# Slot codes and node numbers in a PSUM bank, and the edge MLP's transposes through one shared bank

**Trace summary.** The page is one execution under the profiler, slowest core; times in us unless marked ns, Lnnn a source line. Parts: engine busy times, 40 slices in busy tenths (PEclk is TensorE's granted clock), DMA queues, the critical chain, the costliest instruction groups (busy, mean ns, idle before and its releaser), DMA issues.

```text
span 1901.1 us, 29557 instructions
## 1 busy us (share of the span) xinstructions
PE 1499.2 (79%) x9642; PEld 1197.7 (63%) x9642; DVE 1164.7 (61%) x2838; ACT 868.2 (46%) x1984; POOL 1278.0 (67%) x1211
## 2 busy tenths in 40 slices
PE   3799865667746588888789888787877878799994
PEld 1466544555635476767577777576767777667772
DVE  6999870365857756666465656554444444488883
ACT  0244334456545344444343334345455444466662
POOL 6888774787878877775377777377655577775132
PEclk9899987689878899999799999887788777799997
DMA  1222223867756357777567766633333322233331
GB/s 46 55 64 63 67 68 99 246 180 209 202 144 177 100 134 182 170 181 167 153 170 203 195 192 185 163 115 103 106 106 106 106 78 79 61 128 130 117 114 45
DMA packets 446079, 247.61 MB, mean 130 GB/s; under 512 B 363261, under 2 KB 391228, under 8 KB 445780
## 3 DMA queue, kind: packets, MB, share of 16 engines
q1 hardware_dynamic: 408168, 214.47, 41.0%
q0 software_dynamic: 37760, 31.26, 6.9%
HBM read 155.46 MB, written 91.69 MB: 130 GB/s over the span
## 4 chain that ended last, share of the span: by engine, by line
PE 37%; POOL 26%; issue 11%; ACT 7%; DVE 1%; DMA 1%; POOLq 0%; ACTq 0%; SPq 0%; DVEq 0%
POOL p_xs L2363 13%; POOL p_cio L2354 12%; PE bank_e L1383 6%; PE bank_e L1236 6%; PE bank_fl L1372 4%; PE bank_d L1261 3%; PE bank_e L1248 3%; PE bank_d L1248 3%; PE bank_d L1272 3%; PE bank_e L1437 1%; PE bank_e L1518 1%; PE bank_e L1408 1%; PE bank_e L1421 1%; PE bank_d L1287 1%; PE bank_d L1417 1%
## 5 line engine op out<-in xcount | busy, mean ns | idle before, releaser
L2425 POOL DMA_INDIRECT out_dram<-p_res,out_u x198 | 200.8, 1014 | 163.4 <-SPq L1818 101.8
L2363 POOL DMA_INDIRECT p_xs<-table_x,p_code_x x196 | 197.7, 1009 | 141.6 <-PE bank_e L1236 60.3
L2354 POOL DMA_INDIRECT p_cio<-table_c,row_u x196 | 233.8, 1193 | 80.0 <-issue 59.5
L522 POOL DMA_INDIRECT p_own<-in_x_dram,p_dst_u x198 | 235.9, 1192 | 64.4 <-issue 59.7
L2363 POOL DMA_INDIRECT p_xs<-table_h,p_code_c x196 | 201.3, 1027 | 99.0 <-issue 59.5
L2363 POOL DMA_INDIRECT p_xs<-in_x_dram,src_u x196 | 203.5, 1038 | 59.7 <-issue 59.7
L620 PE MATMUL bank<-p_hot_hi,p_hot_lo 128*128 128x392 f16 x784 | 148.7, 339 | 21.3 <-DVE p_hot_hi L965 20.8
L620 PEld LDWEIGHTS bank<-p_hot_hi,p_hot_lo 128*128 128x128 f16 x784 | 75.5, 100 | 87.6 <-DVE p_hot_hi L965 35.5
L1261 PE MATMUL bank_d<-center,p_xT 128*128 128x128 f32 x784 | 115.7, 294 | 13.0 <-DVE p_hs L2029 7.5
L2016 DVE TENSOR_REDUCE p_var<-p_sq 128x8 f32<-128x512 f32 x98 | 67.1, 685 | 92.1 <-ACT p_sq L1601 91.7
L1261 PEld LDWEIGHTS bank_d<-center,p_xT 128*128 128x128 f32 x784 | 105.1, 205 | 27.8 <-issue 23.0
(11 more groups left out here) (372 smaller groups left out, 3750.3 us busy)
## 6 DMA issues: line engine op xcount, KB each, us to landing
p_seg<-seg_d SPq DMA_DIRECT2D x72, 512.0 KB
p_xin<-in_x_dram SPq DMA_DIRECT2D x97, 256.0 KB, 2.9
out_dram<-p_ot SPq DMA_DIRECT2D x97, 256.0 KB, 2.1
p_res<-in_edge_attr_dram SPq DMA_DIRECT2D x24, 512.0 KB
p_res<-dst_rows SPq DMA_DIRECT2D x24, 512.0 KB, 6.5
seg_d<-p_seg SPq DMA_DIRECT2D x24, 512.0 KB, 6.6
table_h<-p_res SPq DMA_DIRECT2D x48, 256.0 KB, 5.6
table_x<-p_res SPq DMA_DIRECT2D x48, 256.0 KB, 3.9
```

Source lines behind the costliest of these rows:

```text
L522: pool.indirect_dma_start(own[:, o % VO, t * D:(t + 1) * D], None, x, bass.IndirectOffsetOnAxis(ap=dst_u[:, n:n + 1], axis=0), bounds_chec ...
L2354: pool.indirect_dma_start(cio[:, n, :], None, table_c, bass.IndirectOffsetOnAxis(ap=row_u[:, n:n + 1], axis=0), bounds_check=last_c, oob_i ...
L2363: pool.indirect_dma_start(xs[:, g % VG, t * D:(t + 1) * D], None, table, bass.IndirectOffsetOnAxis(ap=rows[:, n:n + 1], axis=0), bounds_ch ...
L2425: pool.indirect_dma_start(out, bass.IndirectOffsetOnAxis(ap=out_u[:, n:n + 1], axis=0), res[:, n, :], None, bounds_check=last_node, oob_is ...
```

**Starting point.**

- time, median of 3: 1898.85 us (1898.49 to 1905.37)
- profiled execution: its time, its span: 1902.84 us, 1901.1 us
- busy: PE, DVE, ACT, POOL: 79%, 61%, 46%, 67% of the span
- chain that ended last, by engine: PE 37%, POOL 26%, issue 11%, ACT 7%
- chain, its largest lines: POOL `p_xs` L2363 13%, POOL `p_cio` L2354 12%
- mean granted TensorE clock: 0.887 of full speed

**Reference program.**

```python
def ssp(x): return jax.nn.softplus(x) - jnp.log(2.0)
# layer 0 (inv_out, inv_in: reciprocal roots of the degrees; mask: src != dst)
def layer(h, W, b):
    hs = h * inv_out
    agg = jax.ops.segment_sum(hs[src] * mask, dst, num_segments=N) + hs
    return jax.nn.leaky_relu((agg * inv_in) @ W + b, negative_slope=0.01)
h = jnp.maximum(_layernorm(x), 0.0)
x = x + layer(layer(h, W1, b1), W2, b2)
# layer 1
w = ssp(ssp(bf @ W1 + b1) @ W2 + b2)          # bf: (25000, 128), the edge MLP
m = node_h[src] * (w * edge_h)
h = segment_sum(m, dst) / max(cnt, 1)
x = x + ssp(ssp(h @ W3 + b3) @ W4 + b4)       # node_h: relu of the layer norm of x
```

**Patch.**

`lo_c` and `hi_c` are no longer SBUF tiles. Bank `fl`, which held the transposes of half of an octet's radial features, holds `dst_f` in its first 196 columns and, behind them, the two codes of up to two batches of octets. The three comparisons on VectorE (one for `seg`, two one-hot) read their broadcast operand from there. All transposes of the radial features go through bank `e0`, half an octet at a time, in the turns that the other transposes take; the second half stands behind the second MLP matmul of the octet before, and ScalarE copies it out after the dense steps of the first half of the beat. The semaphores of the old half in `fl` go.

```diff
--- before.py
+++ after.py
@@ -1105,8 +1105,6 @@
             code_c = sb("code_c", [P, T], U32)
             code_x = sb("code_x", [P, T], U32)
             ioe = sb("ioe", [P, T])
-            lo_c = sb("lo_c", [P, T])
-            hi_c = sb("hi_c", [P, T])
             cf = sb("cf", [P, 4, 6 * J])
             ci = sb("ci", [P, 2, 6 * J], I32)
             hot_lo = hots[:, 0:2 * J * P].rearrange("p (u t i) -> p u t i", t=J, i=P)
@@ -1172,7 +1170,7 @@
                 sem("s2_rk"), sem("s2_staged"), sem("s2_wld"), sem("s2_pace"), sem("s2_wsc"), sem("s2_back"))
             s_dve, s_act = sem("s2_dve"), sem("s2_act")
             S = {n: sem("s2_" + n) for n in (
-                "t", "tc", "et0", "ec0", "e1", "e1l", "w1", "e2", "e2l", "w2", "w", "seg", "hot", "ch", "iol", "io0", "io",
+                "t", "tc", "e1", "e1l", "w1", "e2", "e2l", "w2", "w", "seg", "hot", "ch", "iol", "io0", "io",
                 "cen", "sq", "var", "r0", "r1", "rs", "hs", "w1d", "rl", "h1", "w2d", "rl2", "rest", "h2", "o",
                 "codes", "ca", "ar", "wa", "ar0", "ar1", "ars", "y", "h", "flx", "flc", "odd", "sp", "agg", "yds", "z", "hd", "l", "lr",
                 "lk", "x1", "aggc", "cy0", "cy", "cw", "cr", "clk", "cx", "dc", "dsq", "dvar", "dr0", "dr1", "drs", "dm",
@@ -1191,6 +1189,12 @@
             def y_pairs(o):
 
                 return y[:, o % 2, 0:nt(o) // 2, 0:2 * D].rearrange("p q (t d) -> p q t d", d=D)
+
+            def code_at(part, first, n):
+
+                j = next(b for b in range(5) if first < BATCH_ENDS[b] * J)
+                at = T + 12 * J * (j % 2) + 6 * J * part + first - batch_start[j] * J
+                return fl[:, at:at + n]
 
             def cols(o):
 
@@ -1305,25 +1309,21 @@
                             elif 0 <= c - 3 < NBLK:
                                 dense_w2(c - 3)
 
-                    def step_et(o):
+                    def step_et(o, half):
                         n = nt(o)
-                        pe.wait_ge(s_er[o % 2], edge_loads(o))
-                        need(pe, S["ec0"], o)
-                        for t in range(4):
-                            last = pe.transpose(fl[:, t * P:(t + 1) * P], er[:, o % 2, t], ident[:])
-                        last.then_inc(S["et0"], 1)
-                        need(pe, S["tc"], turns[0])
-                        turns[0] += 1
-                        turned[("et", o)] = turns[0]
-                        for t in range(4, n):
-                            last = pe.transpose(e0[:, (t - 4) * P:(t - 3) * P], er[:, o % 2, t], ident[:])
-                        if n == 4:
-                            last = pe.transpose(e0[:, 0:P], er[:, o % 2, 0], ident[:])
-                        last.then_inc(S["t"], 1)
+                        if half == 0:
+                            pe.wait_ge(s_er[o % 2], edge_loads(o))
+                        if half == 0 or n > 4:
+                            need(pe, S["tc"], turns[0])
+                            turns[0] += 1
+                            turned[("et", half, o)] = turns[0]
+                            for t in range(4):
+                                last = pe.transpose(e0[:, t * P:(t + 1) * P], er[:, o % 2, 4 * half + t], ident[:])
+                            last.then_inc(S["t"], 1)
+                        turned[("er", o)] = turns[0]
 
                     def step_e1(o):
-                        pe.wait_ge(S["ec0"], o + 1)
-                        copied("et", o)
+                        copied("er", o)
                         need(pe, S["w1"], o)
                         n = nt(o)
                         for t in range(n):
@@ -1353,11 +1353,12 @@
                         if 0 <= k - 1 < NO:
                             step_wt(k - 1)
                         if k < NO:
-                            step_et(k)
+                            step_et(k, 0)
                         dense(("B", k, 0))
                         if 0 <= k - 1 < NO:
                             step_e2(k - 1)
                         if k < NO:
+                            step_et(k, 1)
                             step_e1(k)
                         dense(("B", k, 1))
                         for o in range(NO):
@@ -1427,7 +1428,6 @@
                         pe.wait_ge(s_segl[(NO + o) % VS], reloaded(NO + o))
                         if o == 0:
                             pe.wait_ge(S["io"], 1)
-                            pe.wait_ge(S["ec0"], NO)
                         need(pe, S["z"], o)
                         padded(o, NO + o)
                         ends(o, NO + o, lambda q: y[:, o % 2, q, 0:P])
@@ -1587,7 +1587,7 @@
                     def copy(what, o, to, n):
 
                         copies[0] += 1
-                        assert turned[(what, o)] == copies[0]
+                        assert turned[what + (o,) if isinstance(what, tuple) else (what, o)] == copies[0]
                         act.wait_ge(S["t"], copies[0])
                         act.activation(to[:, 0:n], e0[:, 0:n], ACT.Copy).then_inc(S["tc"], 1)
 
@@ -1638,13 +1638,11 @@
                                 if 0 <= c - 1 < NBLK:
                                     dense_hsc(c - 1)
 
-                    def step_ec0(o):
-                        act.wait_ge(S["et0"], o + 1)
-                        need(act, S["e1"], o)
-                        act.activation(erT[:, 0], fl[:], ACT.Copy).then_inc(S["ec0"], 1)
-
-                    def step_ec1(o):
-                        copy("et", o, erT[:, 1], W if nt(o) == J else P)
+                    def step_ec(o, half):
+                        if half == 0:
+                            need(act, S["e1"], o)
+                        if half == 0 or nt(o) > 4:
+                            copy(("et", half), o, erT[:, half], W)
 
                     def step_wtc(o):
                         need(act, S["e2"], o)
@@ -1663,9 +1661,10 @@
                         if 0 <= k - 1 < NO:
                             step_wtc(k - 1)
                         if k < NO:
-                            step_ec0(k)
-                            step_ec1(k)
+                            step_ec(k, 0)
                         dense(("B", k, 0))
+                        if k < NO:
+                            step_ec(k, 1)
                         if 0 <= k - 1 < NO:
                             soft(k - 1, nt(k - 1) * D, e1, "e2", pq, "w2", "e2l")
                         if k < NO:
@@ -1839,7 +1838,7 @@
 
                     def load_radial(o):
                         if o >= 2:
-                            sp.wait_ge(S["t"], turned[("et", o - 2)])
+                            sp.wait_ge(S["t"], turned[("er", o - 2)])
                         edges(er, radial, s_er, o)
 
                     def load_edge_h(o):
@@ -2006,6 +2005,7 @@
 
                     dve.memset(cio[:, T - 1:T, :], 0.0).then_inc(s_init, 1)
                     dve.memset(zrow[:], 0.0).then_inc(s_init, 1)
+                    dve.tensor_copy(fl[:, 0:T], dst_f[:])
                     dve.memset(span_x[:, 0:1], 0.0)
                     dve.memset(y[:, :, :, 2 * D:3 * D], 0.0)
                     link(dve.memset(span_s[:], 0.0))
@@ -2067,7 +2067,7 @@
                         dve.wait_ge(s_rows[o % 2], landed(o, 2))
                         need(dve, s_segs[o % VS], 16 * (o // VS))
                         dve.tensor_tensor(seg[:, o % VS, 0:n], rows[:, o % 2, 0:n * P].rearrange("p (t i) -> p t i", i=P),
-                                          dst_f[:, cols(o)].unsqueeze(2).broadcast_to([P, n, P]),
+                                          fl[:, cols(o)].unsqueeze(2).broadcast_to([P, n, P]),
                                           ALU.is_equal).then_inc(S["seg"], 1)
 
                     def step_w1(o):
@@ -2119,17 +2119,17 @@
                         link(dve.tensor_copy(whole[:, 0], f[0]))
                         dve.tensor_scalar(whole[:, 1], whole[:, 0], 7, None, ALU.logical_shift_right)
                         link(dve.tensor_scalar(whole[:, 0], whole[:, 0], P - 1, None, ALU.bitwise_and))
-                        dve.tensor_copy(lo_c[:, at], whole[:, 0])
-                        link(dve.tensor_copy(hi_c[:, at], whole[:, 1]))
+                        dve.tensor_copy(code_at(0, first, n), whole[:, 0])
+                        link(dve.tensor_copy(code_at(1, first, n), whole[:, 1]))
                         dve.sem_inc(S["codes"], 1)
 
                     def step_hot(o):
                         n = nt(o)
                         need(dve, S["ch"], o - 1)
                         dve.tensor_tensor(hot_lo[:, o % 2, 0:n], iota_lo[:, 0:P].unsqueeze(1).broadcast_to([P, n, P]),
-                                          lo_c[:, cols(o)].unsqueeze(2).broadcast_to([P, n, P]), ALU.is_equal)
+                                          code_at(0, o * J, n).unsqueeze(2).broadcast_to([P, n, P]), ALU.is_equal)
                         dve.tensor_tensor(hot_hi[:, o % 2, 0:n], iota_hi[:, 0:T2].unsqueeze(1).broadcast_to([P, n, T2]),
```

(2 more changed lines are left out.)

**Predicted.** GpSimd's gather queue was taken to set the pace where the change acts: 36 us gained there, about 6 us given back for the edge MLP, next stage about 30 us earlier; 1898.85 - 30 = 1869 us, range 1856 to 1889.

**After the run.** New time over old: 0.9934, so faster.

With the change the kernel takes 1889.95 us (median of 14 runs, 1879.46 to 1892.91), against 1900.24 us (median of 14 runs, 1890.27 to 1914.92) for the kernel before. The ratio is 0.9934 with a 95% interval of 0.991 to 0.9958: faster by 0.7%, some 12 us, where 30 us were forecast. The profiled execution took 1881.35 us (span 1879.5 us); it is one of the shorter ones, so the two profiles stand further apart than the medians do.

The account below looks back on a forecast made before the run.

Parts of the forecast that it names:

- The gain on the queue: GpSimd's 196 gathers of the codes' inputs: issues fall from 1193 to 1009 ns, 36 us by the time codes are gathered.
- The rival that the prediction named: Wide comparisons' length or writes hold GpSimd's issues, not their second SBUF input: queue gains nothing, 1903 us; slower given 0.05.
- The cost of the shared bank: Edge MLP: second half's transposes and 0.60 us copy precede the first matmul, some 1.0 us in each of 25 beats, 25 us.
- The room for it: TensorE's 56.8 us of waits for one-hot matrices take up the added 25 us, though not every beat; about 6 us given back.

Follow-up runs that it names:

- e1: No run but a PSUM bank, the second MLP matmul's; changed kernel with first half of an octet's transposes there, both halves ahead of that matmul: 1864.61 us, ratio 0.9768.

**Why the prediction was wrong in size.**

The direction was right and the size was not: 1869 us (1856 to 1889) had been forecast, and 1889.95 us were measured.

**The main cause.** The change does two things, and in the stage where it acts the second takes away all that the first gives. Putting the codes and node numbers into PSUM shortens GpSimd's issues, and its queue of 196 gathers ends at 593.9 us instead of 625.8. To make room for them, all transposes of the edge MLP go through one bank, and each beat of that MLP (one turn of the stage's loop, with one octet of eight edge tiles) grows by 2 us: 74.6 us for the first six beats against 62.5. TensorE and ScalarE then pace the stage, whatever the queue does. Four kernels show it by the time when the next stage begins:

| next stage begins, us | codes in SBUF (slow queue) | codes in PSUM (fast queue) |
|---|---|---|
| two banks for the transposes | 652.3 (before) | 629.9 |
| one shared bank | 655.9 | 655.5 (the change) |

With two banks the fast queue brings 22.4 us, with one bank next to nothing. (Each figure is from one profiled execution, and the first gather of the stage is issued at 332.5 to 336.2 us in the four, so differences of 3 or 4 us mean little.) With the codes in PSUM and a second bank kept for the transposes, the kernel took 1864.6 us (0.9768 of before, 0.9693 to 0.9844); with the shared bank alone it took 1899.3 us (0.9971, 0.9933 to 1.0009).

**The gain on the queue: right.** The forecast was 36 us, on the reading that an issue of GpSimd is held while VectorE runs a wide comparison with both inputs in SBUF. An issue fell from 1193 to 1024 ns, 33 us in 196; with the transposes in one bank and the operands still in SBUF it stayed at 1195. The rival that the prediction named, that the length or the writes of the comparisons hold the issues, falls: they write the same bytes in the same time (1.21 and 1.80 us), and the issues beside them take 1.00 us. The Trainium skill, page "SBUF — State Buffer", section "Who interferes with whom", states that a VectorE instruction with two SBUF inputs contends with a GpSimd instruction that reads SBUF, its second input coming through the shared read interface; these rows agree with it, as an issue reads its row numbers from an SBUF tile. What the forecast made of the gain was too simple: the next stage was to begin about 30 us earlier, and even with two banks it began 22.4 us earlier and then took 8.9 us less.

**The cost of the shared bank: mis-sized.** The forecast had 1.0 us a beat, 25 us in all, from one copy of 0.60 us and the transposes. Measured were 2.0 us a beat. The shared bank makes TensorE wait twice in each beat, not once: the first half of the transposes of the radial features waits until the bank is copied empty of the octet before (20.7 us in the stage), and the first MLP matmul waits for the copy of the second half (16.5 us); before, these two kinds of wait came to 5.8 us. That is 31 us more, 1.3 us a beat. The second of these waits was in the forecast; the first, 0.84 us in nearly every beat, was not. The other 0.7 us are longer busy times of the same matmuls, as the first six beats show, before and after (columns: window, us, busy time of PE, PEld, DVE, ACT, POOL, then the granted TensorE clock, DMA share, GB/s):

```profile
342.90:405.40 62.50, 44.48 (x268) 38.83 (x268) 22.28 (x38) 37.86 (x65) 48.27 (x47) 0.79 0.76 222
```

```profile
345.20:419.80 74.60, 48.62 (x268) 39.30 (x268) 29.41 (x60) 38.11 (x65) 57.23 (x58) 0.75 0.63 184
```

The same 268 matmuls were busy for 4.1 us more, at a lower granted clock, 0.75 of full speed against 0.79.

**The room for it: counted twice.** This is the step of reasoning that failed. The forecast let the cost disappear in the 56.8 us in which TensorE waited for one-hot matrices, made from the gathered codes, and charged only about 6 us for it. But those waits were the slow queue itself, and the queue's gain is taken out of the same 56.8 us. With the operands in PSUM and two banks for the transposes, 32.9 us of them are left: that was the room. With the change 16.2 us remain, at batch ends where the room cannot be used. By the table above the shared bank costs 3.6 us at the end of the stage while the queue is slow, not far from the forecast 6, and 25.6 us once the queue is fast: more than the 22.4 us that the fast queue brings. The sum can be followed: against the kernel with two banks and a fast queue a beat grows by 1.7 us (74.6 us for six against 64.5), about 42 us in 25 beats by estimate; 16.7 us of it go into the waits (32.9 to 16.2), and the rest is about the 25.6 us measured. No run has a beat that grows by 1.0 us only, so how much of the miss belongs to the size of the cost and how much to the room is not separated.

**Where the measured gain is then.** Not in the stage that was changed. The next stage had waited 8.7 us for gathered `x`; with the queue 32 us ahead these waits are gone, and the stage takes 244.3 us (655.5 to 899.8) instead of 253.1. With the shared bank and the slow queue it waited 4.4 us and took 249.4, so the stage's length follows these waits. At the start of the last stage with edges the changed kernel is 8.9 us ahead (1224.4 against 1233.3): 3.2 us lost (1.5 of them by the first gather of the changed stage, 335.1 against 333.6), 8.8 won, and 3.3 more between the two stages, whose cause was not traced. That is at the lower end of the measured ratio's 8 to 17 us. The two profiles differ by 12.5 us more within that last stage, which the change does not touch. The stretch of that stage before and after (columns: window, us, busy time of PE, PEld, DVE, ACT, POOL, then the granted TensorE clock, DMA share, GB/s):

```profile
1233.30:1626.10 392.80, 318.12 (x1934) 284.22 (x1935) 176.89 (x369) 190.85 (x377) 257.62 (x257) 0.79 0.36 101
```

```profile
1224.40:1604.70 380.30, 303.31 (x1934) 271.36 (x1935) 176.53 (x369) 191.01 (x377) 254.66 (x251) 0.84 0.37 104
```

The same 1934 matmuls were busy for 318 us at a granted clock of 0.79 of full speed and for 303 us at 0.84. The kernel before by itself ranges from 1893.8 us (mean clock 0.890) to 1917.7 us (0.876) in 19 runs, and with the shared bank and the codes in SBUF, a kernel whose time cannot be told from before, the last stage also took 380.0 us at 0.84. So this part is not read as a gain of the codes in PSUM; what sets the clock there is open.

**What to carry to other kernels.**

Waiting time that is caused by a slow engine cannot be spent on new work and also be won back by making that engine faster: first take the gain out of the waits, then see what room is left. When a PSUM bank is given to a new use, what it did before is the price: two transposes that took turns in two banks overlapped with their copies, and in one bank each waits for the copy of the one before, twice a beat. The three VectorE comparisons with a broadcast operand ran no slower with it in PSUM (1.21 us against 1.22, 1.80 against 1.80), and beside a busy GpSimd queue this was worth a bank (0.9768 of before) where the bank could be had without lengthening a chain: here `e1`, the bank of the second MLP matmul, was free at just the time when the transposes needed one.

**What the runs showed of the hardware.**

What holds a GpSimd issue is a VectorE operation with two SBUF inputs that is already running when the issue begins: the issue then ends 0.87 us after that operation ends. Of the 196 issues for the codes' inputs, 65 before the change and 20 after it began with more than 0.13 us of such an operation still to run. Every one of them ended 0.87 us after the operation's end, within 0.01 us, and none of the others took more than 1.02 us. So an issue took up to 2.55 us where the comparison of 1.80 us had only just begun, and about 1.00 us where the issue came first. With one input in PSUM the comparisons held no issue: 52 issues began during one of them after the change, and the longest took 1.00 us. The comparisons themselves were no slower.

The length of the operation sets only how much of it can be left. One of 0.69 us does the same, as after the change, when it had begun 0.07 us before the issue (start us, us, engine, line, operation; VectorE and GpSimd alone):

```profile
478.85 0.69 DVE L2090 TENSOR_TENSOR p_res<-p_res 128x512 f32<-128x512 f32 x1
478.92 1.49 POOL L2354 DMA_INDIRECT p_cio<-table_c,row_u  x1 [0.30 <-issue]
```

Both inputs of the operation at 478.85 lie in SBUF. It ends at 479.54 and the issue at 480.41, 0.87 us later. In the stage behind, before the change, such operations did next to nothing to two issues:

```profile
706.23 1.00 POOL L2363 DMA_INDIRECT p_xs<-in_x_dram,src_u  x1 [0.30 <-issue]
706.26 0.70 DVE L2214 SCALAR_TENSOR_TENSOR p_res<-p_res 128x512 f32<-128x512 f32 x1
706.99 0.69 DVE L2216 TENSOR_TENSOR p_res<-p_res,p_ioii 128x512 f32<-128x512 f32 x1
707.53 1.02 POOL L2363 DMA_INDIRECT p_xs<-in_x_dram,src_u  x1 [0.30 <-issue]
707.60 0.68 DVE L2185 TENSOR_TENSOR p_res<-p_y,b_all 128x512 f32<-128x512 f32 x1
```

The issue at 706.23 began 0.03 us before the operation at 706.26 and took 1.00 us. The issue at 707.53 began when the operation at 706.99 had 0.15 us left, and ended 0.87 us after it; the operation at 707.60, which began behind the issue, added nothing.
